# Vision tower kernel: the projections from high and low parts to native fp32 in pairs on TensorE's row halves, with a new order of the work

### Which function is being tuned?

```
qkv = xt @ w1.T + b1                       # window attention
wei = einsum(Q, K) / scale + pos_emb[...] (+ shift masks)
out = softmax(wei) @ V;  h = out @ w2.T + b2
h = concatenate([cls_tok, h], axis=1)
X = layernorm(h)                           # retention
Q = rope(X @ W_Q); K = rope(X @ W_K); V = X @ W_V
h = h + ((Q @ K.T) * D) @ V
x = layernorm(h)                           # experts
gate_logits = x @ gate_w + gate_b
topk_w = softmax(top_k(gate_logits, 2))
e_out = relu(x @ w1[e] + b1[e]) @ w2[e] + b2[e]
y = x + sum(topk_w * e_out[topk_idx])
h = h + layernorm(y) * gamma + beta
```

### Which lines change?

- All projections (window q, k and v, window output, retention q, k and v, gate, experts' up) are native fp32 with 64 rows, and two of them are issued for the two row halves: the two experts of a couple (even and odd), retention q and k, chunks 0 and 1 with 2 and 3, and window q and k with window v. The high and low parts, their splitting and the additions of low parts go.
- The up projections of a couple are issued together and fill both `up` banks; the next couple waits until both are taken.
- The near part of the retention output is split by key halves (64 and 48 rows) into two banks, which the residual adds one after the other.
- The output bias is added by VectorE (it was a row of ones in the matmul). The two halves of the down result are transposed with the identity and added by VectorE (they were multiplied by a folding matrix).
- Expert 7 goes from ScalarE and GpSimd to VectorE: 10 experts there, 6 on the other two.
- `x_in` has two buffers. All places in the slot and all bank numbers are new.

```diff
-PE_AT = dict(qk=192, v=227, scores=266, probs=348, values=(364, 365), out=379, xn=407, rqk=428, rv=431,
-             rscores=502, state=520, near=523, far=531, x2=567, gate=608, turned=644, open=714, up=(671, 686,
-             696, 701, 717, 720, 741, 743, 753, 757, 769, 770, 780, 786, 789, 792), down=(750, 751, 773, 788,
-             797, 798, 819, 820), fold=835)
-ACT_AT = dict(x=162, k=175, q=190, v=236, exp=292, probs=311, values=336, out=372, norm1=395, xn=419,
-              move_k=450, kt=504, rv=425, norm2=549, x2=556, exp_gate=591, gates=640, relu=(678, 686, 692, 703,
-              749, 773, 785), total=811, norm3=851)
-DVE_AT = dict(v=224, rv=440, softmax=236, normalise=269, stats1=347, xn=396, rotate=400, mask=473, state=489,
-              residual=507, stats2=520, x2=536, top=576, ids=588, inverse=590, gated=(654, 663, 676, 715, 722,
-              734, 755, 778, 779), added=803, stats3=808)
-POOL_AT = dict(x=167, shift=208, normalise=297, root1=325, rotate=429, root2=509, base=642, diff=560,
-               denominator=566, gates=575, gated=(682, 683, 701, 713, 715, 728, 766), root3=815, finish=835)
-SP_AT = dict(x=186, k=185, v_out=229, v=262, gates_out=612, gates=(616, 628, 659, 688), store=832)
-BANK = dict(qk=2, v=4, scores=1, probs=0, values=0, out=3, xn=0, rq=0, rk=3, rv=1, state=3, ret_a=2, x2=4,
-            gate=3, turned=0, fold=3, rscores_a=2, rscores_b=1, ret_b=0)
+PE_AT = dict(qkv=143, scores=249, probs=283, values=(311, 312), out=326, xn=382, rqk=387, rv=388, rscores=452,
+             state=489, near=499, far=500, x2=519, gate=528, turned=609, open=684, up=(652, 661, 685, 697, 733,
+             748, 760, 770), down=(719, 724, 746, 759, 769, 773, 774, 786), fold=799)
+ACT_AT = dict(k=108, q=146, v=135, exp=214, probs=262, values=275, norm1=314, xn=335, move_k=394, kt=408,
+              rv=348, norm2=465, x2=485, exp_gate=520, gates=566, relu=(615, 633, 651, 691, 695, 710),
+              total=757, norm3=789)
+DVE_AT = dict(out=304, softmax=214, normalise=253, stats1=312, rotate=380, mask=430, state=449, residual=462,
+              stats2=466, top=511, ids=548, inverse=555, gated=(638, 648, 674, 684, 685, 704, 709, 725, 736,
+              759), added=781, stats3=784)
+POOL_AT = dict(shift=108, normalise=140, root1=206, rotate=269, root2=358, base=475, diff=405, denominator=410,
+               gates=421, gated=(532, 534, 543, 595, 608, 618), root3=670, finish=683)
+SP_AT = dict(x=108, k=150, v_out=181, v=259, gates_out=588, gates=(623, 625, 659, 649), store=792)
+BANK = dict(qk=4, v=3, scores=0, probs=0, values=0, upper=0, xn=2, rq=2, rk=1, rv_a=4, state=0, ret_a=2, x2=0,
+            gate_a=1, turned=4, fold=1, rscores_a=1, rscores_b=2, ret_b=1, lower=3, rv_b=3, gate_b=2)
 SLOTS_MORE = 6
 
 
-RELU = (1, 3, 5, 7, 9, 11, 13)
+RELU = (1, 3, 5, 9, 11, 13)
...
-            def w_project_qk(n):
-
-                pe.wait_ge(x_ready, n)
+            def w_project(n):
+
+
+                pe.wait_ge(x_loaded[n % 2], 32 * ((n + 1) // 2))
                 if n == 1:
                     pe.wait_ge(setup, SETUP_WINDOW)
-                free(pe, n, ((h2_ready,), 3, 0, 1), ((k_dec_ready,), 3, 0, 1), ((q_ready,), 1, 1, 2))
-                out = bank[BANK["qk"]]
-                for s in range(2):
-                    last = mm(out[:, 0:BT], qk_w[s][:].rearrange("p a b -> p (a b)"), x_split[:], start=(s == 0), stop=(s == 1))
-                last.then_inc(qk_done, 1)
-
-            def w_project_v(n):
-                pe.wait_ge(x_ready, n)
-                if n == 1:
-                    pe.wait_ge(setup, SETUP_WINDOW)
-                free(pe, n, ((x2_split_ready,), 3, 0, 1), ((v_copied,), 1, 1, 1))
-                out = bank[BANK["v"]]
+                free(pe, n, ((v2_ready,), 2, 0, 1), ((gates_split_ready,), 4, 0, 1), ((q_ready,), 1, 1, 2))
+                free(pe, n, ((v2_ready,), 2, 0, 1), ((h1_ready,), 2, 1, 1), ((v_copied,), 1, 1, 1))
+                mm(bank[BANK["qk"]][:, 0:BT], qk_w[0:64].rearrange("p a b -> p (a b)"), x_in[n % 2][0:64, :],
+                   start=True, stop=True).then_inc(qk_done, 1)
                 for t in range(4):
-                    last = mm(out[0:CT, t * 128:(t + 1) * 128], x_split[:, t * CT:(t + 1) * CT],
-                              v_w[:].rearrange("p s n -> p (s n)"), start=True, stop=True)
+                    last = mm(bank[BANK["v"]][0:CT, t * EMB:(t + 1) * EMB], x_in[n % 2][64:128, t * CT:(t + 1) * CT],
+                              v_w[64:128, :], start=True, stop=True)
                 last.then_inc(v_done, 1)
...
                 to = bank[BANK["values"]]
-                for k in range(WPT):
-                    p = wr * WPT + k
+                for k in ((0, 1, 2, 3), (4, 5, 6))[g]:
                     for odd in range(2):
-                        col = (p // 4) * 128 + (p % 4) * 32 + odd * QUERIES
-                        out = to[64 * odd:64 * odd + 64, wr * HALF:(wr + 1) * HALF].rearrange(
-                            "p (a c b) -> p a c b", a=WIN, b=WIN)[:, :, 2 * k + odd, :]
-                        last = mm(out, v_heads[:, k, 2 * odd + wr].rearrange("p h d -> p (h d)"), probs_t[:, col:col + QUERIES],
-                                  start=True, stop=True)
+                        for wr in range(2):
+                            p = wr * WPT + k
+                            col = (p // 4) * 128 + (p % 4) * 32 + odd * QUERIES
+                            out = to[64 * wr:64 * wr + 64, 0:HALF].rearrange(
+                                "p (a c b) -> p a c b", a=WIN, b=WIN)[:, :, 2 * k + odd, :]
+                            last = mm(out, v_heads[:, k, 2 * odd + wr].rearrange("p h d -> p (h d)"),
+                                      probs_t[:, col:col + QUERIES], start=True, stop=True)
                 last.then_inc(av_done, 1)
 
             def w_project_out(n):
...
-                out = bank[BANK["out"]]
-                for c in range(CHUNKS):
-                    last = mm(out[0:CT, c * EMB:(c + 1) * EMB], att_t[:, c * CT:(c + 1) * CT], out_w[:],
-                              start=True, stop=True)
+                free(pe, n, ((v_copied,), -1, 1, 1), ((v2_ready,), 1, 0, 1), ((h1_ready,), 1, 1, 1))
+                for c in (0, 2, 1, 3):
+                    rows = slice(64 * (c // 2), 64 * (c // 2) + 64)
+                    out = bank[BANK["lower" if c // 2 else "upper"]]
+                    last = mm(out[0:CT, (c % 2) * EMB:(c % 2 + 1) * EMB], att_t[rows, (c % 2) * CT:(c % 2 + 1) * CT],
+                              out_w[rows, :], start=True, stop=True)
...
                 for k, out in ((0, bank[BANK["rq"]]), (1, bank[BANK["rk"]])):
-                    for s in range(2):
-                        last = mm(out[:, 0:width(n)], r_w[s][:, 2 * k:2 * k + 2].rearrange("p a b -> p (a b)"),
-                                  xn_split[:, 0:width(n)], start=(s == 0), stop=(s == 1))
+                    rows = slice(64 * k, 64 * k + 64)
+                    last = mm(out[:, 0:width(n)], r_w[rows, 2 * k:2 * k + 2].rearrange("p a b -> p (a b)"),
+                              xn_t[rows, 0:width(n)], start=True, stop=True)
                 last.then_inc(rqk_done, 1)
 
...
-                for c in range(chunks(n)):
-                    last = mm(out[0:CT, c * 128:(c + 1) * 128], xn_split[:, c * CT:(c + 1) * CT],
-                              rv_w[:].rearrange("p s n -> p (s n)"), start=True, stop=True)
+                pe.wait_ge(xn_t_ready, n + 1)
+                free(pe, n, ((gates_split_ready,), 2, 0, 1), ((q_ready,), -1, 1, 2), ((v2_ready,), 1, 0, 1))
+                free(pe, n, ((h1_ready,), 0, 1, 1), ((v_copied,), -1, 1, 1), ((v2_ready,), 1, 0, 1))
+                for c in order(n):
+                    rows = slice(64 * (c // 2), 64 * (c // 2) + 64)
+                    last = mm(bank[BANK["rv_" + "ab"[c // 2]]][0:CT, (c % 2) * EMB:(c % 2 + 1) * EMB],
+                              xn_t[rows, c * CT:(c + 1) * CT], r_w[rows, 4], start=True, stop=True)
...
                 for c in range(chunks(n)):
-                    last = mm(bank[BANK["ret_b" if c // 2 else "ret_a"]][0:CT, (c % 2) * EMB:(c % 2 + 1) * EMB],
-                              att[:, c], v2[:, c], start=(c % 2 == 0), stop=(n == 0))
+                    for side, rows in (("a", slice(0, 64)), ("b", slice(64, CT))):
+                        last = mm(bank[BANK["ret_" + side]][0:CT, c * EMB:(c + 1) * EMB], att[rows, c], v2[rows, c],
+                                  start=(c == 0), stop=(n == 0))
...
+                for c in order(n):
+                    rows = slice(64 * (c // 2), 64 * (c // 2) + 64)
+                    last = mm(bank[BANK["gate_" + "ab"[c // 2]]][0:CT, (c % 2) * EXPERTS:(c % 2 + 1) * EXPERTS],
+                              x2_t[n % 2][rows, c * CT:(c + 1) * CT], gate_w[rows, :], start=True, stop=True)
...
-            def e_up(n, e):
-                if e == 0:
-                    pe.wait_ge(x2_split_ready, n + 1)
-                if e >= 2:
```

(139 more changed lines are left out.)

257 lines of the change are left out of this document (117 added, 140 removed).

### What does the profiler show before the change?

One profiled execution on the slowest core, in us unless ns is written; L12 is line 12 of the kernel. 1 busy time (PEld: TensorE's weight loads), 2 busy tenths in 40 slices (PEclk: granted clock), 3 DMA queues, 4 the chain that ended last, 5 costly groups with the idle time before them and its releaser, 6 DMA issues.

```text
span 791.6 us, 20903 instructions
## 1 busy us (share of the span) xinstructions
PE 747.7 (94%) x6836; PEld 536.3 (68%) x6836; DVE 499.1 (63%) x1487; ACT 512.7 (65%) x1168; POOL 596.1 (75%) x973
## 2 busy tenths in 40 slices
PE   2668999999999999999999999999999999999995
PEld 1558877776777777776776767776777767766542
DVE  3255576676666676676766776676766766676542
ACT  2345577667777677666777677776777677765542
POOL 4234587888778887788878887788878887787774
PEclk9995799999999999999999999999999999999998
DMA  2514475675556645565546644665546645465550
GB/s 74 140 33 100 120 240 168 217 224 143 194 144 203 216 131 164 174 209 174 173 130 204 203 139 159 184 204 165 181 129 210 208 130 178 152 199 194 192 195 13
DMA packets 153131, 130.82 MB, mean 165 GB/s; under 512 B 126656, under 2 KB 137408, under 8 KB 152896
## 3 DMA queue, kind: packets, MB, share of 16 engines
q1 hardware_dynamic: 153024, 129.49, 52.8%
HBM read 118.97 MB, written 7.26 MB: 159 GB/s over the span
## 4 chain that ended last, share of the span: by engine, by line
PE 89%; POOL 3%; issue 3%; DVE 1%; SPq 1%; ACT 1%; DMA 1%; POOLq 0%; DVEq 0%; ACTq 0%
PE up L750 25%; PE down L757 23%; PE bank L544 6%; PE bank L508 4%; PE bank L557 3%; PE bank L565 3%; PE bank L672 3%; PE bank L598 3%; PE bank L772 3%; PE bank L634 2%; PE bank L683 2%; PE down L740 2%; PE bank L485 2%; PE bank L522 1%; PE bank L495 1%
## 5 line engine op out<-in xcount | busy, mean ns | idle before, releaser
L1255 DVE SCALAR_TENSOR_TENSOR hidden<-up,up_bias_neg,gate_rows 128x448 f32<-128x448 f32 (+1 forms) x261 | 174.2, 668 | 150.6 <-PE up L750 141.5
L1402 POOL TENSOR_TENSOR hidden<-hidden,gate_rows 128x448 f32<-128x448 f32 (+1 forms) x203 | 225.4, 1118 | 51.7 <-ACT hidden L968 49.8
L757 PE MATMUL down<-hidden,packed_experts 128*64 128x448 f32 (+1 forms) x928 | 201.8, 546 | 0.0
L750 PE MATMUL up<-x_split,up_wh 128*128 128x448 f32 (+1 forms) x464 | 189.4, 408 | 1.4 <-DVE hidden L1255 1.1
L968 ACT ACTIVATE hidden<-up,packed_experts 128x448 f32<-128x448 f32 (+1 forms) x203 | 126.0, 621 | 87.1 <-PE up L750 83.6
L750 PE MATMUL up<-x_split,up_wl 128*128 128x448 f32 (+1 forms) x464 | 169.9, 366 | 0.0
L750 PEld LDWEIGHTS up<-x_split,up_wh 128*128 128x128 f32 x464 | 89.2, 192 | 68.3 <-issue 58.1
L757 PEld LDWEIGHTS down<-hidden,packed_experts 128*64 128x64 f32 x928 | 54.0, 137 | 59.1 <-issue 45.8
L1356 POOL TENSOR_TENSOR rstd<-var_eps,half_power 112x4 f32<-112x4 f32 (+1 forms) x87 | 87.1, 1001 | 6.8
L750 PEld LDWEIGHTS up<-x_split,up_wl 128*128 128x128 f32 x464 | 89.5, 193 | 3.5
L887 ACT ACTIVATE x<-h,shift,rstd 112x128 f32<-112x128 f32 x113 | 46.7, 483 | 18.1 <-POOL shift L1357 18.1
(11 more groups left out here) (150 smaller groups left out, 1526.9 us busy)
## 6 DMA issues: line engine op xcount, KB each, us to landing
gate_rows<-gates_hbm SPq DMA_DIRECT2D x112, 896.0 KB, 6.1
x_in<-in_x SPq DMA_DIRECT2D x56, 112.0 KB, 2.7
k_heads<-k_sb SPq DMA_DIRECT2D x224, 14.0 KB, 2.3
v_heads<-v_hbm SPq DMA_DIRECT2D x224, 14.0 KB, 4.4
v_hbm<-v_tok SPq DMA_DIRECT2D x28, 112.0 KB, 2.4
rotary<-in_rotary SPq DMA_DIRECT2D x7, 448.0 KB, 4.0
out_y<-h SPq DMA_DIRECT2D x28, 112.0 KB, 2.0
packed_experts<-in_experts SPq DMA_DIRECT2D x1, 1640.0 KB, 8.4
```

The lines of the kernel that those rows point to most:

```text
L750: last = mm(up_ps[e % 2][:, 0:width(n)], up_w[s][:, e], x2_split[n % 2][:, 0:width(n)], start=(s == 0), stop=(s == 1))
L757: last = mm(down_ps[64 * half:64 * half + 64, 0:width(n)], down_w[:, e], hidden[:, (EXPERTS * n + e) % HIDDEN_BUFS, 0:width(n)], start=Fal ...
L1255: dve.scalar_tensor_tensor(hidden[:, (EXPERTS * n + e) % HIDDEN_BUFS, 0:w], up_ps[e % 2][:, 0:w], up_bias_neg[:, e:e + 1], gate_rows[:, e, ...
L1402: TT(middle, middle, gate_rows[:, e, 0:w], ALU.mult).then_inc(gated_pool, 1)
```

### How fast was the old version?

| | before |
|---|---|
| median of 3 runs | 786.04 us |
| the profiled execution, its time | 793.38 us |
| its span in the trace | 791.6 us |
| mean granted clock of TensorE | 0.977 |
| TensorE matmul busy | 747.7 us (94%) |
| TensorE weight load busy | 536.3 us (68%) |
| GpSimd busy | 596.1 us (75%) |
| ScalarE busy | 512.7 us (65%) |
| VectorE busy | 499.1 us (63%) |
| TensorE in the chain that ended last | 89% |

### What did the forecast say?

TensorE was taken as the bound: savings of 1.1 us a block, less about 0.1 for the window projections, taken as 0.95 us a block, 27 us over 28 blocks, gave 759 us, range 736 to 782 us.

### What happened to the run time?

Faster: a run takes 2.9% less time than it did.

The changed kernel takes 767.88 us (median of 4 runs, 759.17 to 768.1) against 786.55 us for the kernel before (median of 4, 785.93 to 796.1; the fourth run was added to the three above). The ratio is 0.9707 with a 95% interval of 0.9652 to 0.9761: 3% faster. The forecast was 759 us, and 736 to 782 us as range.

The account below looks back on a forecast made before the run.

Parts of the forecast that it names:

- the sum goes by TensorE's steps: In a block of 25.3 us, the saving is what TensorE is spared, counted by starts of matmuls.
- The fold: Fold on TensorE, done as four transposes: from 0.72 to about 0.36 us a block.
- the output projection: Window output projection on TensorE, done as pairs: from 0.81 to about 0.4 us a block.
- the strongest way to the other side: Up couples fill both banks; half of eight wait 0.5 us, form changes double: 0.8 us a block more, 808 us; slower 0.09.
- an up couple should take 0.82 us too: Up projections on TensorE: a native fp32 couple on row halves costs 0.82 us, as four matmuls in two parts do.
- about as often as now: TensorE's order in a block: changes of form stay about as frequent, at about 0.1 us each.
- The retention v and the gate: Small matmuls on TensorE: retention v from 0.45 to about 0.25 us, gate from 0.41 to about 0.3 us.
- The window projections: Window projections on TensorE, with unequal row halves: a loss of about 0.1 us a block.
- the start: Ahead of the steady blocks: shorter setup may give 1 to 3 us.

### Why was the prediction right in direction and too large in size?

**The cause of the measured outcome.** TensorE is the bound before and after (busy 260.0 of 260 us in the middle), and its work for a block shrank from 25.30 to 24.79 us: 11.3 us over 22 steady blocks, of the 18.7 us between the medians. The rest comes from a shorter start: in the profiled executions the third block begins 14.1 us earlier (37.3 instead of 51.4 us). With the fold alone put back the period rose by 0.35 us and the time by 7.9 us; with the up projections alone put back to two fp32r matmuls an expert it rose by 0.50 us and the time by 15.8 us, of which 11.0 are the 22 blocks. These two are 0.85 us a block against 0.51 net, because the block pays for six more changes of form (between the whole array, row halves and column halves), at 0.13 to 0.17 us each.

**What held.** That the sum goes by TensorE's steps: every edit of its work moved the period by what it changed in its steps, and less work on VectorE moved nothing. The fold (forecast 0.36 us saved, measured 0.365) and the output projection (0.4 forecast, 0.32 measured). That native fp32 is only worth having in pairs: with both experts of a couple on the same rows the kernel took 949.11 us and a couple 0.74 us more. That the waits from filling both `up` banks at once, the strongest way to the other side, would not bind: TensorE waited 1.7 us for them between 140 and 740 us. The other half of that rival, more changes of form, did come.

**Step that failed: "an up couple should take 0.82 us too", as much as in the two-part form.** The price was taken from a down couple, whose 0.82 us held a share of a change of form: with the order changed so that three down couples follow each other they take 2.41 us, two take 1.66, so the third costs 0.75. The retention q and k pair, entered and left in the same form, takes 0.75 us. Four fp32r matmuls take 0.81 us (0.2035 us each). So the native form of the up projections is worth 0.50 us a block (eight couples of two experts) where nothing was forecast; 0.36 of it is left in their own steps (7.60 to 7.24 us), the rest goes to changes of form beside them. The Trainium skill, page "FP8 and Floating Point Precision", section TensorE Precision Notes, puts true fp32 at four passes through the array; an estimate from that, 4 x 448 columns at 2.4 GHz, is 0.747 us for the two matmuls side by side, and the 0.75 us of this trace agree.

**Step that failed: changes of form come "about as often as now", at about 0.1 us each.** They went from 14 to 20 a block. Up projections in fp32r used the whole array, as transposes do; on row halves they do not, so each transpose among them now has a change at either end: the turns of probs, xn and x went from 1.03 to 1.56 us a block without being touched. With the up projections back on the whole array, the turn of x fell from 0.54 to 0.37 us. An order with two changes more had a period of 25.12 us, one with two fewer 24.53 us, against 24.79: 0.17 and 0.13 us a change. By this estimate six changes more give back 0.8 to 1.0 us a block; added to the net 0.51 us, the matmuls themselves got 1.3 to 1.5 us shorter. The Trainium skill, page "TensorEngine Tiling (Array Packing)", section Key Properties, says that changing the tiling mode drains TensorE; the runs agree in that every change took time, 0.13 to 0.17 us.

**Terms mis-sized.** The retention v and the gate were forecast to save 0.2 and 0.1 us; they saved nothing (0.44 to 0.45, 0.41 to 0.44), as a change of form now stands behind each: with the down couple behind the gate moved away, the gate's step was 0.32 us. For the retention v that was not tried. The window projections were to lose 0.1 us and gained 0.07. The retention scores, not in the forecast, saved 0.19 us, now standing among other row half work. In all 0.95 us a block was forecast and 0.51 measured. The forecast also took its saving 28 times; only 22 blocks run at the steady period, and from the last block's projections to the end it is 112.6 us before and 112.2 after.

**Term mis-sized: the start.** 1 to 3 us were forecast for shorter set-up. The medians leave 7.4 us for the start, and the profiled executions show 13.8 us, all of it ahead of the third block. Before, the retention projection of the first block waited 5.01 us for VectorE, which computed a low part only after 3.5 us of set-up work; from the turn to the projection it was 5.99 us, and is 1.69 us now, which is 4.3 of the 14.1 us. Another 3.0 us lie between that projection and the third block, where bias matmuls stood, and 6.9 us ahead of the turn, which no run takes apart. With the set-up put back that distance stayed 1.69 us and the third block began 2.3 us later: set-up hurt mostly because a VectorE step stood in the chain behind it. So the start made up for what the blocks fell short: the forecast's 27 us were nearly all to come from the blocks, which gave 11.3, and that the time still came within 9 us of 759 is in part luck. The medians leave less than the traces do (18.7 against 25.5 us) since the profiled execution of the kernel before is one of its longer ones; how much of that is TensorE's clock stays open.

### What carries over to other kernels?

Where TensorE is busy all the time, add up its steps from start to start, sorted by the form of the array (whole, row halves, column halves), and count the changes of form in the order that is planned: at 0.13 to 0.17 us each they took back more than half of what this change saved. A new form for the largest group changes the price of its neighbours, so order by form first; moving one couple next to its like was worth 5.1 us here. A price for a matmul should be read where its neighbours have the same form.

### What did the runs show of the hardware that was not expected?

Native fp32 on row halves, two at a time, beats the two-part fp32r form on the whole array: 0.75 against 0.81 us (four matmuls) for the same 448 columns and two experts. One after the other on the same rows it loses: 0.74 us more a couple.

The start depends on when TensorE comes to its upper level. In the changed kernel 56 matmuls of attention values took 3.17 us at 43.40 us, at the lower level (1.2 GHz), and with one couple moved in TensorE's order the same 56 took 1.81 us at 42.97 us, at the upper one (2.4 GHz); the sixth block began at 108.6 and at 98.1 us. The changed kernel stayed at the lower level until about 81 us: four transposes of one shape took 1.01 us at 79.76 us and 0.60 us at 83.29. The granted clock of the profile does not show this; it reads 1.00 in both from 40 to 80 us, so at the start the level is read from the lengths of equal matmuls. TensorE had been busy for 22.45 of the first 40 us in the one and for 22.12 in the other; what brought the upper level so much earlier was not tried. In the kernel before the granted clock is 0.50 from 60 to 80 us, after matmuls at the upper level at 54 us. This is enough to hide 7.3 us of longer periods, so that differences under 10 us are read from the period here, not from the time.
